# Convolution and q, k, v projections as plain fp32 matmuls in an eight-core adaLN block

**Profile.** One profiled execution on the slowest core, in us unless ns is written; L12 is line 12 of the kernel. 1 busy time (PEld: TensorE's weight loads), 2 busy tenths in 40 slices (PEclk: granted clock), 3 DMA queues, 4 the chain that ended last, 5 costly groups with the idle time before them and its releaser, 6 DMA issues.

```text
span 83.7 us, 1359 instructions; the slowest of 8 cores (82.0 to 83.7 us)
## 1 busy us (share of the span) xinstructions
PE 62.7 (75%) x442; PEld 50.8 (61%) x442; DVE 69.8 (83%) x139; ACT 46.2 (55%) x142; POOL 49.1 (59%) x55
## 2 busy tenths in 40 slices
PE   0281899999989679991099993978997658979800
PEld 0221369999979577790093953747966548837700
DVE  0437859999999979999975999999799996769880
ACT  6280362414291848640549859598877726377500
POOL 6306109895959707998008904447999780084650
PEclk9999999999999999999956999999999996599998
DMA  0989999999999930699999710000000000000033
GB/s 8 139 243 326 276 324 318 355 347 334 335 350 331 317 153 4 114 348 250 373 303 313 260 47 4 0 0 4 8 0 0 0 0 0 0 0 0 0 125 125
DMA packets 3754, 13.47 MB, mean 161 GB/s; under 512 B 546, under 2 KB 802, under 8 KB 3236
## 3 DMA queue, kind: packets, MB, share of 16 engines
q1 hardware_dynamic: 3604, 13.26, 50.3%
q10 hardware_dynamic: 144, 0.13, 0.5%
HBM read 12.87 MB, written 0.52 MB: 160 GB/s over the span
## 4 chain that ended last, share of the span: by engine, by line
DVE 52%; issue 12%; DMA 11%; PE 10%; ACT 6%; SPq 3%; POOL 3%; DVEq 0%; POOLq 0%
DVE late_w L577 13%; DMA mod_area<-mod 11%; DVE half_area L624 7%; DVE wqkv_lo L628 6%; DVE neg_max L673 5%; ACT mod_area L469 5%; PE bank L1010 3%; DVE mod_area L684 3%; DVE mod_area L577 3%; PE bank L818 2%; DVE half_area L617 2%; PE bank L820 2%; PE bank L819 2%; DVE conv_area L662 2%; POOL xr L345 1%
## 5 line engine op out<-in xcount | busy, mean ns | idle before, releaser
L329 POOL TENSOR_TENSOR mod_area<-mod_area,row_inv 128x512 f32<-128x512 f32 x8 | 9.6, 1207 | 10.1 <-DVE row_inv L677 10.1
L469 ACT ACTIVATE mod_area<-bank,neg_max 128x128 f32<-128x128 f32 x32 | 11.2, 374 | 6.0 <-DVE neg_max L673 6.0
L577 DVE SCALAR_TENSOR_TENSOR late_w<-late_w,silu_row 128x512 f32<-128x512 f32 x10 | 12.5, 1267 | 0.0
L858 PE MATMUL bank<-h_hi,half_area 128*128 128x256 f32 x72 | 11.6, 318 | 0.3 <-DVE half_area L624 0.3
L858 PEld LDWEIGHTS bank<-h_hi,half_area 128*128 128x128 f32 x72 | 10.8, 225 | 0.5 <-DVE half_area L624 0.5
L298 POOL TENSOR_TENSOR late_w<-late_w,silu_row 128x512 f32<-128x512 f32 x6 | 9.4, 1594 | 0.0
L818 PE MATMUL bank<-c_hi,wqkv_hi 128*128 128x256 f32 x16 | 5.1, 317 | 5.0 <-DVE conv_area L662 3.8
L277 POOL TENSOR_TENSOR rstd<-vare,neg_half 128x1 f32<-128x1 f32 (+1 forms) x4 | 2.5, 629 | 9.2 <-DVE vare L708 5.3
L577 DVE SCALAR_TENSOR_TENSOR mod_area<-mod_area,silu_row 128x512 f32<-128x512 f32 x8 | 6.3, 818 | 0.8 <-DMA mod_area<-mod 0.7
L469 ACT ACTIVATION_READ_ACCUMULATOR mod_area<-bank,neg_max 128x1 f32 x32 | 6.8, 213 | 0.0
L818 PEld LDWEIGHTS bank<-c_hi,wqkv_hi 128*128 128x128 f32 x16 | 3.2, 200 | 5.6 <-DVE conv_area L662 4.0
(11 more groups left out here) (115 smaller groups left out, 175.8 us busy)
## 6 DMA issues: line engine op xcount, KB each, us to landing
late_w<-mod_late SPq DMA_DIRECT2D x4, 1024.0 KB, 15.4
conv_area<-conv_w SPq DMA_DIRECT2D x4, 576.0 KB, 11.8
mod_area<-mod SPq DMA_DIRECT2D x4, 512.0 KB, 10.3
wqkv_raw<-wqkv SPq DMA_DIRECT2D x3, 512.0 KB, 15.9
xr<-x SPq DMA_DIRECT2D x2, 256.0 KB, 4.2
wqkv_raw<-ffn_w SPq DMA_DIRECT2D x1, 512.0 KB, 3.7
wqkv_raw<-ffn_s SPq DMA_DIRECT2D x1, 512.0 KB, 5.9
wo_w<-wo SPq DMA_DIRECT2D x1, 512.0 KB, 11.8
```

The lines of the kernel that those rows point to most:

```text
L329: nc.gpsimd.tensor_tensor(p, p, row_inv[:, w, :].unsqueeze(2).to_broadcast((P, HB, P)), ALU.mult).then_inc(norm_done, 1)
L469: ins = nc.scalar.activation(prob[:, w // 2 % 2, (w % 2) * HB + k, :], heads_of(s_bank(w))[:, k, :], ACT.Exp, bias=neg_max[:, w, k:k + 1], ...
L577: nc.vector.scalar_tensor_tensor(out=weights, in0=weights, scalar=1.0, in1=silu_row[:, :], op0=ALU.mult, op1=ALU.mult, accum_out=modc[:, p ...
L858: mm = nc.tensor.matmul(bank[4 + m][:, 0:NT], weights[:, d, t, m * W:(m + 1) * W], inputs[:, d, t:t + NT], start=d == 0 and n == 0 and t = ...
```

**Timings so far.**

| | before |
|---|---|
| median of 3 runs | 85.92 us (85.53 to 86.86) |
| span of the profiled execution, slowest core | 83.7 us (cores 82.0 to 83.7) |
| PE busy | 62.7 us, 75% |
| DVE busy | 69.8 us, 83% |
| ACT busy | 46.2 us, 55% |
| POOL busy | 49.1 us, 59% |
| DMA | 13.47 MB, mean 161 GB/s |
| chain that ended last | DVE 52%, issue 12%, DMA 11%, PE 10%, ACT 6% |

**Reference program.**

```python
mod = (silu(c) @ wmod).reshape(N, 6, 1, -1)          # sa, ca, ga, sb, cb, gb
ga = sign(ga) * max(|ga|, 0.25); gb = likewise
h = layernorm(x) * (1 + ca) + sa
# attention on h, in fp32
x_ = conv1d(h, conv_w, taps=3, 'SAME') + conv_b      # 512 -> 3 x 128
q, k, v = split(x_, 3)                               # 128 channels each
qh, kh, vh = q @ wq + bq, k @ wk + bk, v @ wv + bv   # 128 -> 16 heads x 64
p = softmax(causal(qh * scale @ kh.T))               # inside blocks of 128 tokens
x = x + ga * (((p @ vh) @ wo + bo) @ proj_w + proj_b)
h = layernorm(x) * (1 + cb) + sb
x = x + gb * fp16(h @ (weight * scales).T)           # 512 -> 512
```

**Change tried.** The convolution and the q, k and v projections take their fp32 operands as they are, one matmul per product in place of three. All splitting of those operands goes, and with it the small edge multiplies on VectorE (GpSimd keeps its own on `h`). No two tensors share memory any more, so the DMA queue waits for nothing before the output, and its order changes. All sixteen late tile sums are on VectorE, at new places in its order. Of the three convolution outputs one moves to VectorE, and of the eight key tiles two move to ScalarE. The scaling of the FFN weights moves to the end of attention.

```diff
--- before.py
+++ after.py
-        conv_area = sb("conv_area", [P, DT * TAPS * 3 * W])
-        cw_raw, = views(conv_area, (DT, TAPS, 3 * W))
-        qh, kh = views(conv_area, (JT, NT), (JT, NT))
+        cw = sb("cw", [P, DT, TAPS, 3 * W])
         mod_area = sb("mod_area", [P, DT * 2 * D])
         mod1_w, = views(mod_area, (DT, 2, D))
         prob, probT = views(mod_area, (2, 2 * HB, P), (2, 2 * HB, P))
-        half_area = sb("half_area", [P, 2 * DT * TAPS * 3 * W], F32R)
-        cw_hi, cw_lo = views(half_area, (DT, TAPS, 3 * W), (DT, TAPS, 3 * W))
-        h2_hi, h2_lo, wT = views(half_area, (DT, NT), (DT, NT), (DT, D))
-        h_area = sb("h_area", [P, TB * HE])
-        h, = views(h_area, (DT, NT + 2))
-        vh, = views(h_area, (TB, HE))
-        wqkv_raw = sb("wqkv_raw", [P, 3, HE])
-        w16 = wqkv_raw[:, 0, :].bitcast(F16).rearrange("p (d n) -> p d n", d=DT)
-        scales16 = wqkv_raw[:, 1, :].bitcast(F16).rearrange("p (d n) -> p d n", d=DT)
-        ga_rows, gb_rows = wqkv_raw[:, 2, 0:D], wqkv_raw[:, 2, D:HE]
-        wqkv_hi = sb("wqkv_hi", [P, 3, HE], F32R)
-        wqkv_lo = sb("wqkv_lo", [P, 3, HE], F32R)
-
-        late_w = sb("late_w", [P, 3, DT, D])
-        LATE_SLOT = {GATE1: 0, SCALE2: 1, SHIFT2: 2, GATE2: 0}
-
-        POOL_TILES = {GATE1: [DT - 1], SHIFT2: range(DT), GATE2: [0]}
-
-        h2 = late_w[:, LATE_SLOT[SCALE2], :, 0:NT]
+        h = sb("h", [P, DT, NT + 2])
+        w_qkv = sb("w_qkv", [P, 3, HE])
+        c = sb("c", [P, 3, NT])
+        qh = sb("qh", [P, JT, NT])
+        kh = sb("kh", [P, JT, NT])
+        vh = sb("vh", [P, TB, HE])
+        late_w = sb("late_w", [P, 4, DT, D])
+        LATE_SLOT = {GATE1: 0, SHIFT2: 1, SCALE2: 2, GATE2: 3}
+        w16 = sb("w16", [P, DT, D], F16)
+        scales16 = sb("scales16", [P, DT, D], F16)
+        wT = sb("wT", [P, DT, D], F32R)
+        h2 = sb("h2", [P, DT, NT])
+        h2_hi = sb("h2_hi", [P, DT, NT], F32R)
+        h2_lo = sb("h2_lo", [P, DT, NT], F32R)
+        ga_rows = sb("ga_rows", [P, D])
+        gb_rows = sb("gb_rows", [P, D])
...
-                sp.dma_start(cw_raw[:, d], conv_w[d]).then_inc(cw_in[d], 16)
+                sp.dma_start(cw[:, d], conv_w[d]).then_inc(cw_in[d], 16)
+
             def load_late(part):
                 sp.dma_start(late_w[:, LATE_SLOT[part]], mod_late[part - GATE1]).then_inc(late_in[part], 16)
-            for m in range(3):
-                sp.dma_start(wqkv_raw[:, m, :], wqkv[:, m, :]).then_inc(wqkv_in[m], 16)
+            for m in range(2):
+                sp.dma_start(w_qkv[:, m, :], wqkv[:, m, :]).then_inc(wqkv_in[m], 16)
             load_late(GATE1)
+            sp.dma_start(w_qkv[:, 2, :], wqkv[:, 2, :]).then_inc(wqkv_in[2], 16)
             load_late(SHIFT2)
-
-            for m in range(2):
-                sp.wait_ge(w_hid[m], WEIGHT_ROUNDS[m])
-                sp.wait_ge(w_lod[m], 1)
-                sp.wait_ge(w2_lod[m], 1)
-            sp.dma_start(w16, ffn_w).then_inc(ffn_in, 16)
-            sp.dma_start(scales16.rearrange("p d n -> p (d n)"), ffn_s.to_broadcast((P, DT * D))).then_inc(scales_in, 16)
+            load_late(SCALE2)
+            sp.dma_start(wo_w[:, :, :], wo).then_inc(wo_in, 16)
             sp.dma_start(pw_raw[:, :], proj_w).then_inc(pw_in, 16)
             sp.dma_start(pb_rows[:, :], proj_b.to_broadcast((P, D))).then_inc(pb_in, 16)
-            load_late(SCALE2)
-            sp.dma_start(wo_w[:, :, :], wo).then_inc(wo_in, 16)
-
-            sp.wait_ge(dot_done[GATE1], DT)
             load_late(GATE2)
+            sp.dma_start(w16[:, :, :], ffn_w).then_inc(ffn_in, 16)
+            sp.dma_start(scales16[:, :, :].rearrange("p d n -> p (d n)"), ffn_s.to_broadcast((P, DT * D))).then_inc(scales_in, 16)
...
-            def product(part, d):
-
-                pool.wait_ge(late_in[part], 16)
-                weights = late_w[:, LATE_SLOT[part], d, :]
-                nc.gpsimd.tensor_tensor(weights, weights, silu_row[:, :], ALU.mult).then_inc(product_done[part], 1)
-
-            def modulated_low(d):
+            def edges(d):
                 pool.wait_ge(h_done, d + 1)
                 e = h[:, d, 0:NT + 2:NT + 1]
                 nc.gpsimd.tensor_tensor(e, e, vec[:, V_EDGE:V_EDGE + 2], ALU.mult).then_inc(edge_done, 1)
-                pool.wait_ge(h_hid, d + 1)
-                pool.wait_ge(edge_done, d + 1)
-                nc.gpsimd.tensor_tensor(h_lo[:, d, :], h[:, d, :], f32(h_hi[:, d, :]), ALU.subtract).then_inc(h_lod, 1)
-
-            def conv_weights_low(d):
-
-                pool.wait_ge(cw2_hid[d], 1)
-                ms = slice(2 * W, 3 * W)
-                nc.gpsimd.tensor_tensor(cw_lo[:, d, :, ms], cw_raw[:, d, :, ms], f32(cw_hi[:, d, :, ms]), ALU.subtract).then_inc(cw2_lod[d], 1)
-
-            def weights_low(m, ns):
-                pool.wait_ge(w_hid[m], WEIGHT_ROUNDS[m])
-                nc.gpsimd.tensor_tensor(wqkv_lo[:, m, ns], wqkv_raw[:, m, ns], f32(wqkv_hi[:, m, ns]), ALU.subtract).then_inc(w2_lod[m], 1)
             for d in range(DT):
-                modulated_low(d)
-                conv_weights_low(d)
-
-            for m in range(2):
-                weights_low(m, slice(D, HE))
+                edges(d)
...
-            product(GATE1, DT - 1)
-            product(SHIFT2, 0)
-            product(SHIFT2, 1)
-            product(SHIFT2, 2)
             normalise(0)
             normalise(1)
-            product(SHIFT2, 3)
             normalise(2)
...
-            conv_weights_high(0)
             for d in range(DT):
-                modulated(d, h_hi, h_high_done)
-                if d > 0:
-                    conv_weights_high(d)
-                modulated(d, h, h_done)
-            weights_high(0, slice(0, HE))
-            weights_high(1, slice(0, D))
+                modulated(d)
...
+            def keys(j):
+                act.wait_ge(k_ready, j + 1)
+                nc.scalar.activation(kh[:, j, :], qk_bank(j, 1)[:, 0:NT], ACT.Identity,
+                                     bias=vec[:, V_BK + j:V_BK + j + 1]).then_inc(k_act_done, 1)
...
             queries(0)
             queries(1)
-            weights_high(1, slice(D, HE))
+            keys(1)
             queries(2)
             queries(3)
-            weights_high(2, slice(D, HE))
+            keys(3)
             values(0)
-            product_sum(GATE1, DT - 1)
             queries(4)
+            exponentials(0)
             queries(5)
-            exponentials(0)
-            for j in range(HB + 2, JT):
-                queries(j)
             exponentials(1)
+            queries(6)
+            queries(7)
             values(1)
             values(2)
-            product_sum(SHIFT2, 0)
-            product_sum(SHIFT2, 1)
             exponentials(2)
             exponentials(3)
...
-            conv_weights_high(0)
-            for d in range(DT):
-                high_edges(d)
-                if d > 0:
-                    conv_weights_high(d)
-                if d + 1 < DT:
-                    modulation1(SCALE1, d + 1)
-                    modulation1(SHIFT1, d + 1)
-                    scale1_of(d + 1)
-                conv_weights_low(d)
-            for m in range(2):
-                weights_low(m, slice(0, D))
+            for d in range(1, DT):
+                modulation1(SCALE1, d)
+                modulation1(SHIFT1, d)
+                scale1_of(d)
...
-            c_low(0)
-            c_low(1)
-            weights_low(2, slice(0, D))
-            keys(0)
-            keys(1)
-            c_low(2)
-            keys(2)
-            keys(3)
-            weights_low(2, slice(D, HE))
             late_dot(GATE1, 0)
             late_dot(GATE1, 1)
+            conv_out(1)
+            keys(0)
             late_dot(GATE1, 2)
+            keys(2)
+            late_dot(GATE1, 3)
+            gate(GATE1, 0)
+            late_dot(SHIFT2, 0)
             maxima(0)
             maxima(1)
             keys(4)
             keys(5)
+            late_dot(SHIFT2, 1)
             keys(6)
+            inverses(0)
             keys(7)
-            inverses(0)
-            scale_ffn()
+            late_dot(SHIFT2, 2)
             inverses(1)
-            gate(GATE1, 0)
+            late_dot(SHIFT2, 3)
             maxima(2)
             maxima(3)
             late_dot(SCALE2, 0)
...
             late_dot(SCALE2, 3)
-            late_dot(GATE2, 1)
+            late_dot(GATE2, 0)
+            scale_ffn()
             outputs(2, 0)
             dve.wait_ge(dot_done[SCALE2], DT)
             nc.vector.tensor_scalar(scale2[:, :], modc[:, SCALE2, :], 1.0, None, ALU.add).then_inc(scale2_done, 1)
-            late_dot(GATE2, 2)
+            late_dot(GATE2, 1)
...
-            def product3(dst, s_hi, s_lo, m_hi, m_lo, start, stop):
-
-                nc.tensor.matmul(dst, s_hi, m_hi, start=start, stop=False)
-                nc.tensor.matmul(dst, s_hi, m_lo, start=False, stop=False)
-                return nc.tensor.matmul(dst, s_lo, m_hi, start=False, stop=stop)
...
```

(142 more changed lines are left out.)

36 lines of the change are left out of this document (2 added, 34 removed).

**Outcome.** Run time went down by 3.7%.

The changed kernel takes 82.26 us (median of 5 runs, 82.11 to 83.13) against 85.86 us for the kernel before in the same measurement; the ratio is 0.963, 95% interval 0.957 to 0.969. It is 3.7% faster. In some executions the cores of one die run at a lower TensorE clock or the slowest core is well behind, and ratios leave these out. The spans of the eight cores are 79.4 to 81.3 us, with a median of 79.85; before they were 82.0 to 83.7 with a median of 83.0. The profiled execution of the kernel after is the slowest of its five (83.13 us).

What follows compares the result with a forecast made beforehand. Bounds: convolution on TensorE with operand splitting mostly on VectorE up to the q and k tiles, then mainly VectorE with ScalarE's exponentials. Sum: 85.9 - 4.9 + 1.2 = 82.2 us, range 79.0 to 85.2.

Steps and rivals of the forecast that it cites:

- The sum: Whole kernel: 85.9 us before, less 4.9 gained by the second pair of maxima, plus 1.2 given back, makes 82.2 us.
- the work behind the third maximum: After the second pair of maxima: nearly the same work as before, but for one more VectorE sum and the FFN scaling.
- Convolution: Convolution on TensorE: 36 plain fp32 products at 0.445 us, 16.0 us instead of 13.0; the stage loses about 1.1 us.
- Slow beginning: Start of the convolution: TensorE's slow early pace lasts to 18.2 us, with about 2.9 us lost.
- the forecast 31.0: End of the convolution, starting at 12.1 us, was put at 31.0 us; before, the first q product stood at 29.88.
- The strongest way to a slower kernel: Dense fp32 matmuls keep the slow pace through the whole convolution: 32 us, kernel about 95 us; slower at all had chance 0.09.
- First and third maximum: Attention's row maxima: first at 37.2 us instead of 40.09, 2.9 gained; second pair about 43.5 instead of 48.43, 4.9 gained.
- The tail: Behind the second pair of maxima: one more VectorE sum and the FFN weight scaling, 1.2 us, give 1.2 us back.
- The total: Whole kernel: 82.2 us; faster by over 2% had chance 0.75, within 2% 0.16, slower 0.09.

**Why the time came out as predicted, and which steps were off.**

**The main cause.** The kernel went from 85.86 to 82.26 us because VectorE no longer stands in the way of the first row maximum of attention. Before, that maximum waited for VectorE's late sums (the dot products that form the late modulation vectors): 5.08 us of them in the chain of waits, ending at 40.09 us. They started late, because VectorE had splitting and key tiles to do until then, and they were slow, about 1.7 us each, with GpSimd's late products beside them. The slowest core of the kernel before:

```profile
33.18 6.35 POOL L298 TENSOR_TENSOR late_w<-late_w,silu_row 128x512 f32<-128x512 f32 x4
33.33 1.67 DVE L628 TENSOR_TENSOR wqkv_lo<-wqkv_raw,wqkv_hi 128x512 fp32r<-128x512 f32 x1
34.93 1.77 DVE L577 SCALAR_TENSOR_TENSOR late_w<-late_w,silu_row 128x512 f32<-128x512 f32 x1
```

Now those ahead of the first maximum take 0.69 us each and run in the idle time of the convolution and the key tiles. The first maximum came 3.8 us earlier (median of the cores, 40.1 to 36.3 us), the third 5.5 us earlier (48.7 to 43.2 us).

That VectorE's queue of work was the hold-up, and not TensorE's pace, is shown in the kernel before itself. With only its gate 1 sums put behind the first maxima, and one small reciprocal with them, and all splitting still done, the first maximum came at 35.7 us and the third at 45.5 (medians). So 3.2 of the 5.5 us at the third maximum were to be had by the order alone; the other 2.3 came with the rest of the change.

How much of the rest is the missing splitting, how much GpSimd's silence beside the sums and how much their place is only bounded. With the four gate 1 sums put together ahead of the first maximum again, but nothing on GpSimd beside them, the changed kernel had that maximum 1.1 us later and took 83.25 us, ratio 0.970 [0.962, 0.978] against 0.963 [0.957, 0.969] without. With the six sums put back on GpSimd and ScalarE, but the rest left at their new places, it took 81.86 us, no loss. No run put both back, and none put the splitting back, so the part of each alone stays open.

**The condition that the prediction did not name.** The sum gave the DMA queue no term. Yet the gain is only kept because the queue runs on, which the separate buffers allow. With the queue held until the fourth query tile in the changed kernel, and its loads in the order of the kernel before, the time was 86.9 us at best. Every core then waited for the scale 2 weights after its third maximum, 2.1 us at least and 6.51 us on the slowest. The chain of waits of the kernel before showed no late load, and nothing in it could: the weights had landed before the late maximum was done. The prediction took the work behind the third maximum to be nearly the same as before, which holds only with the queue free, and gave no argument for it.

**Convolution: direction right, size off.** The prediction took 0.445 us for a plain fp32 matmul of 256 columns and a loss of 1.1 us up to the first q product. Measured: two records 0.216 us apart from start to start, 0.43 us in all, so 72 x 0.216 = 15.6 us in place of 16.0. The first q product moved by 0.2 us only (29.98 to 30.15). The price of the form is real but was hidden in the stage, for the kernel before lost time there to its splitting. With three fp32r matmuls per product on unsplit operands, everything else as in the changed kernel but for the place of one bias sum, the kernel took 80.06 us, ratio 0.933 [0.926, 0.940], with its first q product at 27.6 us (median): plain fp32 costs about 2.6 us. With the 2.3 us that the scaling costs (below), the 3.6 us of the result can be read as about 8.5 us for the missing splitting, the new places and the free queue, less 2.6 and 2.3; this takes the parts to add up, which no run tests, and the 2.6 comes from one kernel whose weights were not the real ones.

**Slow beginning: right in kind, too large.** The prediction had the half pace last to about 18 us, with about 2.9 us lost. Early in the convolution the records of the changed kernel are 0.427 us apart, later 0.216. On the slowest core this lasts to about 17 us, on one that started at 12.3 us to about 16.2, and the loss is 2.0 us by the median of the cores (1.6 to 3.0). The granted clock reads 1.00 throughout. The slowest core (records of the convolution alone: busy time of PE and PEld, clock, DMA share, GB/s; x counts the records that touch the microsecond):

```profile
15.00:16.00 1.00, 1.00 (x4) 0.77 (x3) 1.00 1.06 357
...
17.00:18.00 1.00, 1.00 (x5) 0.84 (x5) 1.00 1.01 350
18.00:19.00 1.00, 1.00 (x6) 0.86 (x6) 1.00 1.07 354
19.00:20.00 1.00, 1.00 (x7) 0.86 (x6) 1.00 0.91 314
```

These two terms, 0.4 and 0.9 us too large, less a start that was about half a microsecond later than the 12.1 us assumed, make up the 0.9 us by which the first q product came earlier than the forecast 31.0. The strongest way to a slower kernel, that the slow pace would hold through all the dense fp32 work, did not happen. The Trainium skill, page "TensorE: Matmul & The Clock Gate", section "What's actually happening", says that the throttled state is the default and activity releases it, with a level of 1.2 GHz and one of 2.4; the pace of the records agrees, the granted clock of this stretch does not show it.

**First and third maximum.** Forecast 2.9 and 4.9 us of gain, measured 3.8 and 5.5. The 0.9 us by which the convolution was priced too high are found again at the first maximum, and 0.6 of them at the third.

**The tail: right in kind, half in size.** For the part behind the third maximum the prediction gave 1.2 us back for the scaling of the FFN weights, by its length in the kernel before, and named one more late sum on VectorE there without giving it a time. Measured: about 2.35 us given back between the third maximum and the end. With the scaling left out, the changed kernel took 80.18 us, ratio 0.936 [0.929, 0.944], 2.3 us less, and the part from the third maximum to the end was 1.9 us shorter. The mis-sized term is the length of the scaling in its new place: 2.27 us beside a GpSimd addition of 1.71 us that it overlaps, where it was 1.2 us. The remaining 0.5 us fits the sum that was given no time (0.61 us behind the first outputs); no run took out that sum alone. The Trainium skill, page "SBUF — State Buffer", section "SBUF: two separate sides", says that GpSimd and VectorE share one pair of ports as an exclusive lock, so that when a VectorE operation with two inputs in SBUF meets a GpSimd operation that reads SBUF, the later one waits for the other in full. That fits this pair: GpSimd's addition ends at 60.39 us, 1.19 us after the scaling has started, and the scaling takes 1.07 us longer than alone. It fits the late sums too, which took 1.77 us beside GpSimd before and 0.69 us alone after.

**The total.** 85.9 - 5.5 + 2.35 is 82.7 by the medians of the cores in one execution of each kernel; 82.26 was measured, 82.2 predicted. That the prediction hit to 0.1 us owes something to errors that cancel: at the third maximum it had 0.6 us too little gain, in the tail 1.1 us too little loss, and the remaining 0.4 to 0.5 us is the difference between the profiled executions and the medians of all.

**What to carry to other kernels.**

When work is taken off an engine, look at the first consumer that had stood behind it, and time the gain there, per core; then ask which load must have landed for the earlier consumer to go on, because a queue that was early enough for the slow kernel may be late for the fast one. Try the order of the busy engine alone before rewriting its work: here it was worth 3.2 of 5.5 us at the third maximum. Price an operation that moves by its neighbours in the new place: the same scaling was 1.2 us in one and 2.27 us beside GpSimd. A plain fp32 matmul against three fp32r ones is a trade of two records of 0.216 us (256 columns) against three of about 0.12 us, and against all the splitting on the other engines.

**What the runs showed of the hardware.**

At the full pace a plain fp32 matmul of 256 columns leaves two records 0.216 us apart, and an fp32r one leaves one record per 0.12 us. In the first microseconds of the convolution these are 0.427 and 0.213 us, though the granted clock reads 1.00.

After 2.65 us of idle TensorE at 59.5 to 62.1 us, eight records took 2.08 us, and 1.16 us where the idle time was 0.47 us and the clock stayed at 1.00. The granted clock read 0.65 and 0.66 over the two stretches of 5 us from 60 us on; it stood at the level of 1.2 GHz from about 61.5 to 68.4 us and at that of 2.4 GHz before and after. The wait does not always bring this about: on another core of the same execution the clock stayed at 1.00 behind 2.64 us of waiting, and the eight records took 1.16 us. From the third maximum to the end that core took 36.45 us, six others 36.4 to 36.7 and the slowest 37.2, so the lower level cost the end at most about 0.7 us.

The loads of the eight cores did not run at one rate. With the queue held, the slowest core got 141 GB/s at 40 to 45 us and 231 at 45 to 50, another one 298 and 285, and the fifth maximum stood at 49.1 us on that one and at 54.35 on the slowest. The windows of 40 to 45 us, the slowest core first (busy time of PE, PEld, DVE, ACT and POOL, then granted clock, DMA share, GB/s):

```profile
40.00:45.00 5.00, 4.94 (x34) 3.20 (x34) 3.91 (x10) 3.35 (x15) 2.43 (x2) 1.00 0.97 141
...
40.00:45.00 5.00, 4.93 (x33) 2.62 (x31) 3.34 (x8) 3.35 (x14) 2.43 (x2) 1.00 1.06 298
```

A load that is just in time on one core can be 5 us late on the next, and the time of the kernel is that of its slowest core.
